# Second attention: query heads in pairs of 64 contraction rows, maxima computed across group borders, operand splitting on GpSimd

### What is the reference?

```python
def _L1_attn_ref(x, Wq, Wk, Wv, Wo):
    B, S, D = (2, 512, 512)
    H, G = (32, 8)
    GS = H // G
    HD = D // H
    b, s, _ = x.shape
    q = (x @ Wq.T).reshape(b, s, G, GS, HD)
    k = (x @ Wk.T).reshape(b, s, G, HD)
    v = (x @ Wv.T).reshape(b, s, G, HD)
    scores = jnp.einsum('bqgjd,bkgd->bgjqk', q, k) / np.sqrt(HD).astype(np.float32)
    qpos = jnp.arange(s)
    mask = qpos[:, None] < qpos[None, :]
    scores = jnp.where(mask, -jnp.inf, scores)
    w = jax.nn.softmax(scores, axis=-1)
    ctx = jnp.einsum('bgjqk,bkgd->bqgjd', w, v).reshape(b, s, D)
    return ctx @ Wo.T
```

### Which lines change?

- The contraction of one head shrinks to 64 rows: three parts of 16 rows (high times high, low times high, high times low; the product of both low parts is left out), two rows of maxima, the rest zeros. Two heads lie in rows 0 to 63 and 64 to 127 of one tile, and the two products of a pair are issued one behind the other, each on its own 64 rows. The masks stay products over all 128 rows, one for each head, now behind both products.
- A transpose of one tile serves two heads, and one copy of all 128 rows takes it out of PSUM: per group 2 fills for k, 4 for q, 4 for q with the maxima, 2 for the output, where it was 2, 8, 8 and 2. The second copy of k is gone.
- A turn has 24 steps of one pair each. Within a group the first-pass maxima of the next group run through all steps, and the fills of the last maxima fall in the first steps of the following turn, over the group's border. Second-pass products run two slots ahead (`LAG`) with four sets of exponentials (`RING`) instead of two; q and k have three buffers.
- Splitting q, k and v (`build`) moves from VectorE to GpSimd, up to two groups ahead. The turns are written out in full, in place of a device loop of two turns.

```diff
-    MROW = 4 * HD1
+    HALF, BANKS, RING, LAG, TRIPLE = NT // 2, 3, 4, 2, 3
+    ROWS, MROW, PAIR = 64, 3 * HD1, 2
...
+    ORDER = [(s, 0) for s in range(LAG)]
+    for s in range(SLOTS):
+        ORDER.append((s, 1))
+        if s + LAG < SLOTS:
+            ORDER.append((s + LAG, 0))
+    STEPS = len(ORDER)
+    LAST = [ORDER.index((s, 1)) for s in range(SLOTS)]
...
+    def weigh_at(n):
+        return [s for s in range(SLOTS) if LAST[s] + 2 == n]
+
+    def fills(g):
+
+        out = [(0, "m", g, 1, 0), (1, "m", g, 1, 1)] if g >= 0 else []
+        if g >= 1:
+            out += [(3, "o", g - 1, 0, 0), (5, "o", g - 1, 0, 1)]
+        if g + 1 < G1:
+            out += [(8, "q", g + 1, 1, 0), (9, "q", g + 1, 1, 1), (13, "m", g + 1, 0, 0), (14, "m", g + 1, 0, 1)]
+        if g + 2 < G1:
+            out += [(16, "k", g + 2, 0, 0), (17, "k", g + 2, 0, 1), (19, "q", g + 2, 0, 0), (20, "q", g + 2, 0, 1)]
+        return out
...
-                mm = pe.matmul(out, qt[e][j][:, i * P:(i + 1) * P], kt0[:, lo:lo + n], start=True, stop=True)
...
+                for h in range(2):
+                    at = 2 * (NP1 * (PAIR * g + p) + c) + h
+                    rows = slice(ROWS * h, ROWS * h + MROW)
+                    pe.wait_ge(s_max, at + 1)
+                    mm = pe.matmul(p1_ps[at % BANKS][:, 0:n], qt[g % TRIPLE][p][rows, i * P:(i + 1) * P],
+                                   kt[g % TRIPLE][rows, lo:lo + n], start=True, stop=True)
+                    if not 0 <= diag < used:
+                        mm.then_inc(s_p1, 1)
+                if 0 <= diag < used:
+                    for h in range(2):
+                        bank = p1_ps[(2 * (NP1 * (PAIR * g + p) + c) + h) % BANKS]
+                        mm = pe.matmul(bank[:, diag:diag + P], ident_b[:], mask_q[:], start=False, stop=True, skip_group_check=True)
+                        mm.then_inc(s_p1, 1)
...
-                mm = pe.matmul(out, ktm[e][:, k * P:(k + 1) * P], qt[e][j][:, h * 512 + lo:(h + 1) * 512], start=True, stop=True)
...
+                for h in range(2):
+                    at = 2 * (STEPS * g + n) + h
+                    rows = slice(ROWS * h, ROWS * h + ROWS)
+                    pe.wait_ge(s_exp, at + 1)
+                    mm = pe.matmul(p2_ps[at % BANKS][:, lo:512], kt[g % TRIPLE][rows, k * P:(k + 1) * P],
+                                   qt[g % TRIPLE][p][rows, h2 * 512 + lo:(h2 + 1) * 512], start=True, stop=True)
+                    if diag < 0:
+                        mm.then_inc(s_p2, 1)
...
+                    if g >= 0:
+                        pass2(g, n)
+                    if g + 1 < G1:
+                        pass1(g + 1, n // NP1, n % NP1)
+                    if g >= 0:
+                        for s in weigh_at(n):
+                            weigh(g, s)
...
-                    act.activation(ktm[e][:, cols], fill_ps[:], ACT.Copy)
-                    act.activation(kt0[0:MROW, cols], fill_ps[0:MROW, :], ACT.Copy).then_inc(s_free, 1)
-                elif kind == "q":
-                    act.activation(qt[e][j][0:MROW, cols], fill_ps[0:MROW, :], ACT.Copy).then_inc(s_free, 1)
-                else:
-                    act.activation(qt[e][j][MROW:MROW + 32, cols], fill_ps[MROW:MROW + 32, :], ACT.Copy).then_inc(s_free, 1)
...
+                dst = kt[g % TRIPLE] if kind == "k" else qt[g % TRIPLE][p]
+                act.activation(dst[:, cols], fill_ps[:], ACT.Copy).then_inc(s_free, 1)
...
+            link = Chain(pool, s_pool)
+
+            def build(g):
+
+                if g >= 2:
+                    pool.wait_ge(s_fill, FILLED["m", g - 2, 1, 1])
...
+                link(pool.tensor_copy(k2[:, :, :, part[0]], ks))
+                pool.tensor_copy(k2[:, :, :, part[2]], ks)
+                pool.tensor_tensor(k2[:, :, :, part[1]], ks, k2[:, :, :, part[0]].bitcast(F32), ALU.subtract).then_inc(s_ka, 1)
+                link(pool.tensor_copy(q4[:, :, :, part[0]], qs))
+                pool.tensor_copy(q4[:, :, :, part[1]], qs)
+                pool.tensor_tensor(q4[:, :, :, part[2]], qs, q4[:, :, :, part[0]].bitcast(F32), ALU.subtract).then_inc(s_qa, 1)
+                if g >= 2:
+                    pool.wait_ge(s_av, SLOTS * (g - 1) + RING)
+                pool.tensor_copy(va[g % 2][:, :, 0:HD1], vs).then_inc(s_va, 1)
```

More of the change, by code:

```diff
@@ L1180, in layer1_heads @@
     qkv, ctx = K["qkv"], K["ctx"]
-    HALF, BANKS = NT // 2, 3
-    MROW = 4 * HD1
-    qa = st.sb("qa", [P, NT, GS1, P], F32R)
-    ka = st.sb("ka", [P, NT, P], F32R)
+    HALF, BANKS, RING, LAG, TRIPLE = NT // 2, 3, 4, 2, 3
+    ROWS, MROW, PAIR = 64, 3 * HD1, 2
+    qa = [st.sb(f"qa{e}", [P, NT, PAIR, P], F32R) for e in range(2)]
+    ka = [st.sb(f"ka{e}", [P, NT, P], F32R) for e in range(2)]
     va = [st.sb(f"va{e}", [P, NT, 32]) for e in range(2)]
[L1186 to L1191, removed]
+    qt = [[st.sb(f"qt{e}{p}", [P, N], F32R) for p in range(PAIR)] for e in range(TRIPLE)]
+    kt = [st.sb(f"kt{e}", [P, N], F32R) for e in range(TRIPLE)]
+    ex = [[st.sb(f"ex{c}{j}", [P, 512]) for j in range(GS1)] for c in range(RING)]
+    mx = [st.sb(f"mx{p}", [P, 2, NT, 2]) for p in range(PAIR)]
+    mm_ = st.sb("m", [P, 2, NT])
     sums = st.sb("sums", [P, N])
@@ L1217, in layer1_heads @@
     SLOTS, NP1 = len(P2), len(P1)
[L1221 to L1245, removed]
+    ORDER = [(s, 0) for s in range(LAG)]
[5 more added lines that the diff above has]
+    LAST = [ORDER.index((s, 1)) for s in range(SLOTS)]
+    assert STEPS == PAIR * NP1
+    def weigh_at(n):
[9 more added lines that the diff above has]
+        return out
+    FIRST = [(0, "k", 0, 0, 0), (0, "k", 0, 0, 1), (0, "q", 0, 0, 0), (0, "q", 0, 0, 1)]
+    TAIL = [(0, "o", G1 - 1, 0, 0), (0, "o", G1 - 1, 0, 1)]
+    FILLED, FREED, AT = {}, {}, [0, 0]
+    for x in FIRST + [y for g in range(-1, G1) for y in fills(g)] + TAIL:
+        AT[x[1] == "o"] += 1
+        FILLED[x[1:]] = sum(AT)
+        FREED[x[1:]] = (s_freeo if x[1] == "o" else s_free, AT[x[1] == "o"])
+    FILL_ORDER = sorted(FILLED, key=FILLED.get)
     with nc.Block() as block:
@@ L1249, in _, with fill @@
         def _(pe):
[L1250 to L1267, removed]
+            pe.sem_inc(s_av, RING)
+            def fill(x):
+                _, kind, g, p, h = x
+                if kind == "k":
+                    pe.wait_ge(s_ka, g + 1)
+                if kind == "q":
+                    pe.wait_ge(s_qa, g + 1)
+                if kind == "m":
+                    pe.wait_ge(s_mq, PAIR * g + p + 1)
+                if kind == "o":
+                    pe.wait_ge(s_sum, 2 * g + h + 2)
+                n = FILLED[x[1:]]
+                if n > 1:
+                    pe.wait_ge(*FREED[FILL_ORDER[n - 2]])
                 for t in range(HALF):
@@ new lines, in pass2 @@
+            def pass2(g, n):
+                s, p = ORDER[n]
+                h2, k, lo, first = P2[s]
+                diag = k * P - h2 * 512
+                if s == 0:
+                    pe.wait_ge(*FREED["m", g, p, 0])
+                if s == HALF:
+                    pe.wait_ge(*FREED["m", g, p, 1])
+                for h in range(2):
[6 more added lines that the diff above has]
+                        mm.then_inc(s_p2, 1)
+                if diag >= 0:
+                    for h in range(2):
+                        bank = p2_ps[(2 * (STEPS * g + n) + h) % BANKS]
+                        mm = pe.matmul(bank[:, diag:diag + P], ident_b[:], mask_k[:], start=False, stop=True, skip_group_check=True)
+                        mm.then_inc(s_p2, 1)
@@ L1312, in weigh @@
+            def weigh(g, s):
                 h, k, lo, first = P2[s]
@@ L1316, in weigh @@
                     pe.wait_ge(s_va, g + 1)
-                pe.wait_ge(s_exp, GS1 * (SLOTS * g + s) + GS1 + 3)
+                pe.wait_ge(s_exp, 2 * (STEPS * g + LAST[s]) + 2 + BANKS)
                 for j in range(GS1):
-                    mm = pe.matmul(sum_ps[32 * j:32 * j + 32, first:512], va[e][:, k, :],
-                                   ex[s % 2][j][:, first:512], start=(k == 0), stop=(k == 4 * h + 3))
+                    mm = pe.matmul(sum_ps[32 * j:32 * j + 32, first:512], va[g % 2][:, k, :],
+                                   ex[s % RING][j][:, first:512], start=(k == 0), stop=(k == 4 * h + 3))
@@ L1321, in weigh, with turn @@
                 mm.then_inc(s_av, 1)
[L1324 to L1332, removed]
+            def turn(g):
+                todo = fills(g)
                 for n in range(STEPS):
-                    s, j = n // GS1, n % GS1
                     for x in todo:
@@ L1336, in turn @@
                         if x[0] == n:
[L1337 to L1361, removed]
+                            fill(x)
@@ new lines, in turn @@
+                    if g >= 0:
[5 more added lines that the diff above has]
+                            weigh(g, s)
+                    if g >= 1:
+                        for s in weigh_at(n + STEPS):
+                            weigh(g - 1, s)
```

(115 more changed lines are left out.)

102 lines of the change are left out of this document (19 added, 83 removed).

### Where does the old version spend its time?

The page is one execution under the profiler, slowest core; times in us unless marked ns, Lnnn a source line. Parts: engine busy times, 40 slices in busy tenths (PEclk is TensorE's granted clock), DMA queues, the critical chain, the costliest instruction groups (busy, mean ns, idle before and its releaser), DMA issues. The chain is left out here.

```text
span 3721.8 us, 59831 instructions
## 1 busy us (share of the span) xinstructions
PE 3252.0 (87%) x19424; PEld 2658.2 (71%) x19424; DVE 2240.1 (60%) x5243; ACT 1739.4 (47%) x2746; POOL 17.8 (0%) x28
## 2 busy tenths in 40 slices
PE   4999999977977999959849999999879779999598
PEld 4999999966855555548749999999667655555486
DVE  5676776755664666453546767766556646664525
ACT  3555555532232666632235555555322326666332
POOL 0000000000000000000000000000000000000000
PEclk9999999998988999979969999999889879999899
DMA  1000000022310000022110000000223100000221
GB/s 49 18 17 17 17 17 25 1 68 76 87 63 1 1 1 0 1 74 73 48 52 18 17 17 17 17 25 1 68 78 85 63 1 1 1 0 1 80 68 51
DMA packets 119011, 122.35 MB, mean 33 GB/s; under 512 B 24640, under 2 KB 82752, under 8 KB 118848
## 3 DMA queue, kind: packets, MB, share of 16 engines
q1 hardware_dynamic: 118848, 120.39, 11.0%
HBM read 103.59 MB, written 16.78 MB: 32 GB/s over the span
## 5 line engine op out<-in xcount | busy, mean ns | idle before, releaser
L549 PE MATMUL heads_fill<-heads_w,xT_hi 128*128 128x384 f32 x2048 | 531.8, 340 | 12.9 <-DVE heads_w L743 12.9
L1463 DVE TENSOR_REDUCE heads_mx<-heads_p 128x1 f32<-128x512 f32 (+3 forms) x768 | 393.6, 553 | 229.2 <-PE heads_p L1293 146.3
L586 PEld LDWEIGHTS heads_agg_ps<-heads_vn,heads_attn 128*128 128x128 f32 x4096 | 490.8, 191 | 25.1 <-DVE heads_attn L785 3.8
L586 PE MATMUL heads_agg_ps<-heads_vn,heads_attn 128*128 128x128 f32 x4096 | 493.2, 275 | 4.5 <-ACT heads_agg L677 2.4
L1029 PE MATMUL gu_gu<-xT_hi,gu_w 128*128 128x512 f32 x1408 | 449.7, 401 | 42.5 <-DVE gu_w L1083 42.5
L785 DVE TENSOR_TENSOR heads_attn<-heads_aff 128x1024 f32<-128x1024 f32 x256 | 313.2, 1224 | 253.5 <-PE heads_agg_ps L586 150.6
L1386 ACT ACTIVATE heads_ex<-heads_p 128x512 f32<-128x512 f32 (+3 forms) x768 | 357.5, 490 | 181.7 <-PE heads_p L1307 140.4
L549 PEld LDWEIGHTS heads_fill<-heads_w,xT_hi 128*128 128x128 f32 x2048 | 368.9, 190 | 16.3 <-DVE heads_w L743 13.7
L1029 PEld LDWEIGHTS gu_gu<-xT_hi,gu_w 128*128 128x128 f32 x1408 | 268.7, 191 | 109.2 <-issue 44.1
L664 ACT ACTIVATE heads_aff<-heads_sim,heads_hc 128x1024 f32<-128x1024 f32 x256 | 285.3, 1114 | 128.1 <-PE heads_sim L575 122.4
L549 PE MATMUL heads_fill<-heads_w,xT_lo 128*128 128x384 f32 x1024 | 344.4, 336 | 0.0
(11 more groups left out here) (207 smaller groups left out, 4723.3 us busy)
## 6 DMA issues: line engine op xcount, KB each, us to landing
w_raw<-in_Wkv SPq DMA_DIRECT2D x32, 384.0 KB, 4.2
gu_raw_gu<-in_gu_words SPq DMA_DIRECT2D x22, 512.0 KB, 4.7
out_wraw<-in_Wo SPq DMA_DIRECT2D x40, 256.0 KB, 3.2
w_raw<-in_Wqg SPq DMA_DIRECT2D x32, 256.0 KB, 3.6
mid<-out_new SPq DMA_DIRECT2D x32, 256.0 KB, 2.0
down_x<-mid SPq DMA_DIRECT2D x32, 256.0 KB, 2.7
gu_sc_gu<-in_gu_scales SPq DMA_DIRECT2D x22, 256.0 KB, 4.5
gu_raw_down<-in_down_words SPq DMA_DIRECT2D x22, 256.0 KB, 3.3
```

Source lines behind the costliest of these rows:

```text
L549: mm = pe.matmul(out, xT[x][:, k, j * P:(j + 1) * P], w[y][:, k, :], start=(k == 0 and (x, y) == PAIRS[0]), stop=(k == KD - 1 and (x, y) = ...
L586: mm = pe.matmul(agg_ps[:, t, :], attn[j % 2][:, t * P:(t + 1) * P], vn[e][:, j, :], start=(j == 0 and t % HALF == 0), stop=(j == NT - 1), ...
L1463: dve.tensor_reduce(mx[j % 2][:, i, lo // 512:lo // 512 + 1], p1_ps[c % BANKS][:, 0:used], AX.X, ALU.max).then_inc(s_max, 1)
```

### How long did it take before?

| what | value |
|---|---|
| median of 3 executions | 3725.2 us (3723.84 to 3726.39) |
| profiled execution, first to last instruction | 3721.8 us |
| mean granted TensorE clock | 0.947 of full speed |
| TensorE matmul busy | 3252.0 us (87%) |
| VectorE busy | 2240.1 us (60%) |
| ScalarE busy | 1739.4 us (47%) |
| GpSimd busy | 17.8 us (0%) |
| second pass products, first start to last start in both batches | 1201.0 to 3440.2 us |

### Faster or slower?

New time over old: 1.0112, so slower.

The changed kernel takes 3768.6 us (median of 4 executions, 3744.5 to 3780.0), the kernel before 3725.6 us: a ratio of 1.0112, 95% interval 1.0077 to 1.0148. It is about 1.1% slower. The profiled execution, the quickest of the four, has a span of 3742.8 us and a mean granted clock of 0.896, where it was 0.947.

What follows compares the result with a forecast made beforehand. TensorE was taken as the bound, about 48 us a turn; losing 4.3 us of transposes and 12 us by pairing, with imperfect overlap, gave 37 to 38 us. Saving 150 us over 14 turns meant 3575 us, between 3515 and 3650.

Steps and rivals of the forecast that it cites:

- the rate of the old rows: TensorE in the old kernel: 348 matmuls fit in 50 us, so a turn of 336 takes about 48 us.
- the first and last turns: First and last turns of the stage, bound by VectorE and ScalarE: hardly move; the saving is in 14 full turns.
- The largest term: TensorE's products: two heads on separate row halves run at the same time, taking 12 of an estimated 24 us a turn.
- A turn of 37 to 38 us: Full turns: three engines at 28 to 31 us will not overlap fully, so 37 to 38 us, saving about 10.5 us each.
- the floor: Full turns: ScalarE needs about 29.5 us, VectorE 24.6 us for maxima plus some 3; TensorE would need about 31.
- The way to slower that was named: Paired products: halves do not overlap, paired banks stall TensorE; turn 51 us, kernel some 3765 us; chance of slower 0.05.

### Why was the prediction wrong?

The prediction was 3575 us, faster; the kernel became slower, 3768.6 against 3725.6 us.

**The main cause is TensorE's clock.** The change lets TensorE idle about 2 us at each border of two groups, because a transpose in the first step of a turn waits for maxima that VectorE has just begun. After each such spell the granted clock fell to half, and with paired products it stayed there for 13 to 41 us, while TensorE was busy with hardly a gap: mean clock of the stage 0.76, before 0.97. With these transposes one and two steps later, and nothing else of substance changed, the kernel took 3621.4 us at a stage clock of 0.96, 147 us less. The waits themselves are 32 us of that at most (1.98 us at 16 borders); the rest is the clock. With each wait filled by eight products that nobody reads, TensorE did more and the kernel took 3647.4 us, 121 us less. With the border left as it was and the pairing alone undone, the same 1.98 us of idling were followed by 3 to 7 us at half clock at most, and the kernel took 3640.1 us. Most of the loss needs both: without pairs, the later transposes won 43 us (3640.1 to 3596.7 us), with pairs 147.

**The step that failed.** The prediction added TensorE's work up at the rate of the old rows, in which the clock was 1.00, and never asked what the change would do to that clock. Its warning was there to be read: in the old kernel an idle spell of 1.75 us was followed by a fall too, at 1353 us, and the clock was back at 1360 us. These windows of the kernel before (TensorE; busy us, granted clock) show it:

```profile
1352.00:1353.00 1.00, 0.37 (x5) 1.00 0.00 0
1353.00:1354.00 1.00, 1.00 (x6) 0.70 0.00 0
...
1359.00:1360.00 1.00, 1.00 (x6) 0.50 0.00 0
1360.00:1361.00 1.00, 1.00 (x10) 0.88 0.00 0
```

The prediction also held that the first and last turns would hardly move. In the changed kernel the stage began with 82 us at half clock, which took in the first turn, and ended with 48 us of it; in the old one these were stretches of 21 and 10 us and of 6 us.

**The largest term was mis-sized.** The prediction took 12 us of TensorE off each turn for pairing, half of an estimated 24 us of products, on the evidence of the weighing (the products with the values), whose eight matmuls follow each other without another kind between them. Measured at full clock, a turn with pairs is 40.7 us and one without them 41.7 us: 1.0 us. The halves overlap as assumed (0.34 against 0.55 us for a pair of 512 columns), but two thirds of the pairs are followed by masks over the whole array, and the product behind those masks starts 0.22 us after them instead of 0.10 us. With a step's masks put behind both of its pairs the turn fell to 39.0 us; in the kernel without pairs the same reordering left it at 42.0 us. The Trainium skill, TensorEngine Tiling (Array Packing), section Tiling Modes (Key Properties), says that changing the tiling mode drains TensorE; the trace agrees, with 0.12 us more behind the masks.

**What came near.** A turn of 37 to 38 us was forecast from 48; with the transposes at the border later it is 40.7 us at full clock, and 39.0 with the masks put together as well. But the gain has another source than the prediction gave: with the pairing undone and these transposes later, a turn still falls from 49.0 to 41.7 us. What the rest of the change holds (fewer transposes and copies, the splitting off VectorE, another order of the steps) must share these 7.3 us. It was not taken apart, save for one part: with the splitting back on VectorE, the paired kernel with the later transposes took 3651.8 us instead of 3621.4. That VectorE and ScalarE would set the floor, at 28 to 31 us a turn, never came to bear; but for the waits at the borders, TensorE is the engine that the others wait for.

**The way to slower that was named** met the time (3765 us) with the wrong mechanism: halves that do not overlap and banks that stall TensorE between products. That the time was met is chance. The halves overlap. TensorE's weight loads do wait for banks, which ScalarE's exponentials free. With pairs and the later transposes these waits are, between 1250 and 1480 us, all at full clock (total us, times, longest):

```profile
PEld heads_p L1303 <- ACT heads_ex L1374: 15.8, 29, 0.8
```

That is 2.8 us a turn. In the kernel before, the same view gives 10.0 us between 1210 and 1350 us, 3.5 us a turn, so the change did not add to these waits.

**What stays open** is what in the paired products keeps the clock down. Eight unread 512-column products over all 128 rows in a row, at half clock, were followed by full clock, at 1202 us of the one kernel that ran them and at 1217 us of the other. Two in every step of the first turn, with pairs between them, did not bring it up, and that kernel took 3679.0 us, 32 us more than without them. The profile counts the passages between half array and whole array as busy; whether they keep the clock down was not tested by itself.

### What carries over to other kernels?

Read the granted clock beside the busy share before pricing a change to TensorE: a rate taken from rows at full clock holds only if the change neither opens an idle spell nor leaves TensorE with products after which the clock stays low. Price a pair of half-array products together with what is issued right behind it, and put whole-array work of several pairs together. At a seam of a pipeline, place the step that waits for another engine's last result a little later than it could go: here issuing two groups of transposes one and two steps later was worth 147 us.

### What did the runs show of the hardware that was not expected?

- TensorE can be busy without a gap in the profile and stay at half clock: with paired products it was busy 20.00 of 20 us from 1200 to 1220 us of the changed kernel, at a granted clock of 0.50. The Trainium skill, TensorE: Matmul & The Clock Gate, section What's actually happening, says that the clock follows how busy TensorE was of late; the falls behind idle spells agree, this stretch is not explained by the busy share of the profile.
- Work that nobody reads can pay: eight products of 128x512 in each border's 2 us wait took the kernel from 3768.6 to 3647.4 us. Two of them in each step of a turn of paired products that sat at half clock already cost 32 us. Eight in a row at half clock (1196.59 to 1200.35 us) were followed by full clock at 1202 us.
- A half-array pair of 256 columns with its masks takes longer (0.53 us) than the same two products over all 128 rows with theirs (0.42 us), at the same clock.
